# Lowering the attention scores in their PSUM bank with VectorE in 17 of 48 steps

**Profiler page.** How to read it: one execution, slowest core, us unless ns; L and a number is a source line. 1 busy time by engine, 2 the same in 40 slices (tenths; PEclk the granted TensorE clock), 3 DMA queues, 4 the chain that set the end, 5 groups by cost and what they waited for, 6 DMA issues and landing times.

```text
span 257.0 us, 3887 instructions; the slowest of 8 cores (252.0 to 257.0 us)
## 1 busy us (share of the span) xinstructions
PE 240.2 (93%) x1236; PEld 191.2 (74%) x1240; DVE 178.0 (69%) x285; ACT 144.4 (56%) x407; POOL 150.6 (59%) x159
## 2 busy tenths in 40 slices
PE   6499989986998999998999999999999999999995
PEld 4278778865886888886888877887687678587883
DVE  1579879756639886677776678997798672655743
ACT  4359656575574968627565553854378554345220
POOL 1069999956768999605867745677557956010000
PEclk9679999999899999999999999999999999999999
DMA  6999235044000000006999600409998899400001
GB/s 166 175 347 257 85 68 179 0 87 160 1 0 3 0 0 0 4 0 193 193 210 244 225 0 4 163 0 159 158 164 237 146 149 173 86 0 3 0 3 41
DMA packets 8451, 26.22 MB, mean 102 GB/s; under 512 B 1392, under 2 KB 2032, under 8 KB 6768
## 3 DMA queue, kind: packets, MB, share of 16 engines
q0 software_dynamic: 1152, 9.44, 22.2%
q1 hardware_dynamic: 7280, 16.54, 21.6%
HBM read 35.15 MB, written 0.26 MB: 138 GB/s over the span
## 4 chain that ended last, share of the span: by engine, by line
PE 70%; POOL 11%; DMA 6%; DVE 4%; issue 3%; ACT 3%; SPq 1%; DVEq 0%; POOLq 0%; ACTq 0%
PE banks L460 5%; PE banks L466 5%; PE banks L469 5%; PE banks L573 4%; PE banks L700 4%; PE banks L528 4%; PE banks L549 4%; PE banks L550 4%; PE banks L548 4%; PE banks L571 4%; PE banks L602 4%; PE banks L570 4%; PE banks L556 4%; DMA kv_plain<-in_wk 3%; DMA work_plain<-in_x 3%
## 5 line engine op out<-in xcount | busy, mean ns | idle before, releaser
L1049 POOL TENSOR_TENSOR work<-work_plain,work 128x512 fp32r<-128x512 f32 x48 | 63.1, 1320 | 33.6 <-ACT work L905 27.4
L902 ACT ACTIVATE work_plain<-banks 128x512 f32<-128x512 f32 x48 | 28.8, 600 | 36.5 <-PE banks L556 33.9
L1172 DVE TENSOR_REDUCE mx<-banks 128x1 f32<-128x512 f32 (+1 forms) x48 | 31.7, 686 | 17.6 <-PE banks L528 17.6
L460 PE MATMUL banks<-work 128*128 128x512 f32 x108 | 31.0, 408 | 1.1 <-ACT work L777 1.1
L466 PE MATMUL banks<-work 128*128 128x512 f32 x108 | 29.4, 392 | 0.0
L469 PE MATMUL banks<-work 128*128 128x512 f32 x108 | 29.2, 390 | 0.0
L905 ACT ACTIVATE work<-banks 128x512 fp32r<-128x512 f32 x48 | 28.7, 598 | 0.0
L992 POOL TENSOR_TENSOR work_plain<-work_plain 128x512 f32<-128x512 f32 x16 | 24.2, 1515 | 3.3 <-ACT work_plain L838 1.5
L1242 DVE TENSOR_TENSOR banks<-banks,work_plain 128x512 f32<-128x512 f32 x35 | 24.1, 687 | 0.8 <-ACT work_plain L902 0.6
L460 PEld LDWEIGHTS banks<-work 128*128 128x128 f32 x108 | 20.4, 196 | 5.0 <-issue 1.3
L466 PEld LDWEIGHTS banks<-work 128*128 128x128 f32 x108 | 20.6, 191 | 4.6
(11 more groups left out here) (154 smaller groups left out, 525.6 us busy)
## 6 DMA issues: line engine op xcount, KB each, us to landing
kv<-in_wexp POOLq DMA_DIRECT2D x6, 1152.0 KB, 19.3
kv_plain<-in_wq SPq DMA_DIRECT2D x4, 1024.0 KB, 7.9
work_plain<-in_wo SPq DMA_DIRECT2D x4, 1024.0 KB, 9.9
work<-in_wexp POOLq DMA_DIRECT2D x2, 1152.0 KB, 23.2
q_plain<-in_ctxt SPq DMA_DIRECT2D x8, 256.0 KB, 3.8
work_plain<-in_sw SPq DMA_DIRECT2D x1, 1536.0 KB, 28.0
kv_plain<-in_wk SPq DMA_DIRECT2D x4, 256.0 KB, 4.9
kv_plain<-in_wv SPq DMA_DIRECT2D x4, 256.0 KB, 8.5
```

What stands on the lines that cost most here:

```text
L460: pe.matmul(ps, high[:, c], weights[:, 0, c], start=(c == 0), stop=False)
L902: act.activation(p[:, s % RING], ps_s[s % RING], ACT.Exp, scale=SCALE).then_inc(p_done, 1)
L1049: pool.tensor_tensor(pl[:, s % RING], p[:, s % RING], ph[:, s % RING].bitcast(F32), ALU.subtract)\
L1172: dve.tensor_reduce(mx[:, g % 2, heads[0]:heads[1], c:c + 1].rearrange("p h a -> p (h a)"), ps_m[max_bank(j)][:, 0:count * n].rearrange("p ...
```

**Starting point.**

| what | value |
|---|---|
| median of 3 runs | 260.17 us |
| the profiled execution | 258.78 us |
| its span, slowest core (core 0) | 257.0 us |
| spans of the 8 cores | 252.0 to 257.0 us |
| TensorE busy | 240.2 us, 93% of the span |
| VectorE busy | 178.0 us, 69% |
| GpSimd busy | 150.6 us, 59% |
| ScalarE busy | 144.4 us, 56% |
| TensorE's share of the chain that ended last | 70% |
| the 48 shift matmuls (line 556) | first starts at 118.0 us, last at 214.5 us |

**Task.**

```python
q = _rope(_rms_norm((draft_hidden @ Wq.T).reshape(bsz, draft_len, H, HD)), ...)       # 16 heads
k = _rope(_rms_norm((kv_in @ Wk.T).reshape(bsz, total_len, KVH, HD)), ...)            # 4 groups
k = jnp.repeat(k, N_REP, axis=1)
v = jnp.repeat(v, N_REP, axis=1)
scores = jnp.einsum('bhqd,bhkd->bhqk', q, k) * SCALE
probs = jax.nn.softmax(scores, axis=-1)
attn = jnp.einsum('bhqk,bhkd->bhqd', probs, v)
return attn @ Wo.T
```

**Modification.** In 17 steps (tiles 6, 7, 11 of group 0; 5, 6, 7, 11 of groups 1 and 2; 2, 5, 6, 7, 9, 10, 11 of group 3) the fourth matmul is left out, and VectorE adds the negated maxima to the bank in place, before ScalarE reads it. The maxima are spread over all partitions once for each group by one matmul into `ps_gr`, and ScalarE copies them from there to SBUF. In a step of VectorE the new operation, which belongs to the tile two steps ahead, stands after the sum of the exponentials and before `add_head` and the maxima.

```diff
+VEC_SHIFT = ((6, 7, 11), (5, 6, 7, 11), (5, 6, 7, 11), (2, 5, 6, 7, 9, 10, 11))
+VEC_STEPS = tuple(g * KT + kt for g in range(KVH) for kt in VEC_SHIFT[g])
+MAX_SPREAD = 10
...
+        lowered_by = [oraw] + [kv_plain[:, 0, g % 2 * 512:(g % 2 + 1) * 512] for g in range(1, KVH)]
...
                     pe.matmul(ps_s[s % RING], kl[:, g, keys], q[:, g, 0], start=False, stop=False)
-                    pe.matmul(ps_s[s % RING], kh[:, g, keys], q[:, g, 1], start=False, stop=False)
+                    mm = pe.matmul(ps_s[s % RING], kh[:, g, keys], q[:, g, 1], start=False, stop=s in VEC_STEPS)
+                    if s in VEC_STEPS:
+                        mm.then_inc(s_mm, 1)
 
                 def shift(s):
 
                     g = s // KT
+                    if s in VEC_STEPS:
+                        return
                     pe.wait_ge(diagm_done, g + 1)
                     pe.matmul(ps_s[s % RING], minus[:, :], diagm[:, g % 2], start=False, stop=True).then_inc(s_mm, 1)
+
+                def spread_maxima(g):
+
+                    pe.wait_ge(diagm_done, g + 1)
+                    if g == 0:
+                        pe.wait_ge(v_low, KT)
+                    elif g == 1:
+                        pe.wait_ge(max_copied, 1)
+                    else:
+                        pe.wait_ge(x_added, REP * (g - 1))
+                    pe.matmul(ps_gr, minus[:, :], diagm[:, g % 2], start=True, stop=True).then_inc(max_spread, 1)
...
                 def sums(g):
 
                     pe.wait_ge(acc_done, (KT - 1) * (g + 1) - (g == KVH - 1))
+                    if g < KVH - 1:
+                        pe.wait_ge(max_copied, g + 2)
...
                     values(s)
+                    if s == 1:
+                        spread_maxima(0)
+                    elif kt == MAX_SPREAD and g + 1 < KVH:
+                        spread_maxima(g + 1)
...
-                    act.wait_ge(s_mm, s + 1)
+                    if s in VEC_STEPS:
+                        act.wait_ge(lowered, VEC_STEPS.index(s) + 1)
+                    else:
+                        act.wait_ge(s_mm, s + 1)
...
+                    if s == 2 or (kt == KT - 1 and g + 1 < KVH):
+                        spread = 0 if s == 2 else g + 1
+                        act.wait_ge(max_spread, spread + 1)
+                        if spread == 1:
+
+                            act.wait_ge(s_mm, KT)
+                        copy(lowered_by[spread], ps_gr).then_inc(max_copied, 1)
...
                                           p[:, s % RING], ALU.add).then_inc(acc_done, 1)
+                    if s + 2 in VEC_STEPS:
+                        dve.wait_ge(s_mm, s + 3)
+                        dve.wait_ge(max_copied, (s + 2) // KT + 1)
+                        dve.tensor_tensor(ps_s[(s + 2) % RING], ps_s[(s + 2) % RING], lowered_by[(s + 2) // KT], ALU.add)\
+                            .then_inc(lowered, 1)
                     if g and OUT_AT < kt <= OUT_AT + REP - (g == KVH - 1):
                         add_head(g - 1, kt - OUT_AT - 1)
```

More of the change, by code:

```diff
@@ L80 @@
 OUT_AT = 3
+VEC_SHIFT = ((6, 7, 11), (5, 6, 7, 11), (5, 6, 7, 11), (2, 5, 6, 7, 9, 10, 11))
+VEC_STEPS = tuple(g * KT + kt for g in range(KVH) for kt in VEC_SHIFT[g])
+MAX_SPREAD = 10
+assert min(VEC_SHIFT[0]) >= 5 and all(min(v) >= 2 for v in VEC_SHIFT)
 HALVES = tuple(slice(j * D // 2, (j + 1) * D // 2) for j in range(2))
@@ L322, in build @@
         part_sums = sem("part_sums")
+        max_spread, max_copied, lowered = sem("max_spread"), sem("max_copied"), sem("lowered")
         sw_high_done, sw_low_done = sem("sw_high_done"), sem("sw_low_done")
```

**Estimate beforehand.** The prediction took TensorE to bound the loop. Its terms, -3.0 us for matmuls saved, +4.4 for stalls and +0.4 for group 3's last tiles, summed to +1.8 us, so 262.0 us, with a range of 258.2 to 264.2.

**Outcome.** Run time went up by 2.0%.

The changed kernel takes 264.23 us (median of 4 runs, 263.79 to 266.33) against 260.0 us (median of 4, 258.09 to 262.14) for the kernel before: a ratio of 1.0204, with a 95% interval of 1.0116 to 1.0292. The ratio compares the means of the fast runs, 264.65 against 259.36 us; the 262.14 us of before counts as a slow run. The changed kernel is slower, by about 5.3 us (3.0 to 7.6); whether by more than 2% stays open. The profiled execution took 263.79 us.

What follows compares the result with a forecast made beforehand.

Steps and rivals of the forecast that it cites:

- What bounds the loop: In the loop TensorE is the bound, busy for all 27.00 us of both inner stretches; VectorE has 20.05 and 22.48.
- The saving: On TensorE in the loop, leaving out 17 shift matmuls and adding 4 spreading ones saves 13 x 0.23 = 3.0 us.
- the sum: For the whole kernel: -3.0 + 4.4 + 0.4 = +1.8 us.
- The place and number of the stalls: In steps 4 and 5 of groups 1 to 3, TensorE's projection waits for a head's addition: six stalls.
- The cost of a stall: At TensorE's projections: four stalls of about 0.8 us and two of 0.6, in all 4.4 us.
- The end of group 3: Last tiles of group 3, lowered in a row, may add 0.4 us through the longer way over ScalarE and GpSimd.
- ScalarE's copies: ScalarE's four copies of the spread maxima, 0.6 us each, fit into its idle time.
- the likeliest case: For the whole kernel's time: a result within 1% of the kernel before, chance 0.56.

**Why the prediction was right in its main mechanism and missed on the size.**

The main cause of the loss is an order on VectorE. A step is one tile of 128 keys; the attention loop is measured from its first score matmul to its last projection matmul, and it took 103.1 us before the change and 108.2 us after. In steps 4 and 5 of groups 1 to 3 the lowering (VectorE's subtraction of the maxima in the bank) stands ahead of the addition of a projected head. VectorE works in order, so the addition waits for scores that it doesn't need, and TensorE's next projection, which uses the same bank, waits for the addition. The proof is one swap: with the addition put ahead of the lowering, and every instruction kept, the loop fell from 108.2 us to 102.9 us, and the kernel from 264.2 to 259.5 us. With the six steps whose lowering stands there given back to the matmul instead, the loop took 103.7 to 103.8 us and the kernel 259.4 us.

The Trainium skill, "TensorE: Matmul & The Clock Gate", section "Architectural detail: the array is 16× 32×32, not 1× 128×128", says that VectorE's queue is strictly first in, first out. The trace agrees: VectorE idled for 0.22 us in front of the lowering in step 4 of group 1, although the head to be added had been ready since 151.00, and started the addition only behind it, at 152.34.

**What bounds the loop: right.** The prediction took TensorE as the bound, since it was busy throughout from 140 to 194 us. With only the four spreading matmuls added, the loop grew by 1.0 us, and four matmuls are 0.94 us.

**The saving: right in its price, wrong in its count.** It was put at 13 x 0.23 = 3.0 us, 17 matmuls less and 4 more. The change leaves out 18, since its list has 3 + 4 + 4 + 7 steps, and the trace has 30 shift matmuls instead of 48. So 14 were saved, 3.3 us at the measured 0.235. The steps whose scores VectorE lowers, and that hold no wait, are 0.23 to 0.25 us shorter in the trace, one matmul each, and the four spreads showed as steps 0.23 to 0.24 us longer. With the right count the sum would have been +1.6 us instead of +1.8.

**The place and number of the stalls: right.** Six waits were forecast at the projections of steps 4 and 5 of groups 1 to 3, and the trace has just these six at the projections, 4.5 us of idle time.

**The cost of a stall: the step that failed, together with the end of the loop.** The prediction put six stalls at 4.4 us, from 1.73 us between the start of the last score matmul and the projection, where 0.93 pass without a wait. Measured in step 4 of group 1, it was 151.30 to 153.23, or 1.93 us. The 0.20 us that are missing are the two hand-overs: 0.04 from TensorE's last score matmul to VectorE, and 0.15 from the end of the addition (153.08) to the start of the projection. Another 0.07 came behind the stall, where the projection kept TensorE for 0.53 us until the next scores (153.23 to 153.76) instead of the 0.46 before the change. That is 0.27 us for each stall and 1.6 us for six: they cost about 6.0 us, not 4.4, and the distances between the first score matmuls of these six steps, before and after, give 6.0 too. The idle time of 4.5 us that the profile gives is close to the forecast by chance. It is counted from the modelled end of the last matmul, 0.40 us after its start, where the next could have started after 0.23. Distances between starts show the whole loss.

The Trainium skill, on the same page and in the same section, says that TensorE can pull a weight load ahead of matmuls that are still running. Without a wait the trace agrees: the weight load of the projection starts at 152.81, together with the last value matmul, in step 4 of group 1 before the change. Where the projection waits for VectorE, its weight load starts at 153.20, 0.03 us ahead of its own matmul, so the wait also costs that lead. The 0.07 us behind the stall go with it; that it is their cause was not tested.

**The end of group 3: too small, and by another way.** The prediction allowed 0.4 us for the last tiles, through the longer way over ScalarE and GpSimd. The stretch from the value matmuls of tile 9 to those of tile 10 grew by 1.46 us. Only 0.18 of it is a wait for GpSimd, the way that was forecast; the rest is TensorE waiting for VectorE's last sum of exponentials. With tiles 9, 10 and 11 given back to the matmul the loop fell from 108.2 to 107.4 us, although three matmuls came back, and this wait was gone. VectorE had work without a gap from 215.66 to 220.25 us. Its load on average, 22.83 us of the 27 from 167 to 194 us, didn't show that. What hadn't been added up were its operations in the last steps.

**ScalarE's copies: right by themselves, not together with the lowerings.** They were forecast to fit into idle time. With the spreads and copies alone they cost 0.07 us. With the lowerings, the starts of groups 2 and 3 lost 0.3 and 0.6 us, a term that the prediction didn't have. There GpSimd's low part of the exponentials took 1.75 and 1.61 us instead of 1.30, while VectorE made a low part of feed-forward weights at the same time, and a value matmul waited for GpSimd. This way is read from the traces and was not tested by a run.

Together: the loop came out at +5.1 us where the sum was +1.8. The six stalls add 1.6, the end of the loop 1.1 (1.46 less the 0.4 allowed) and the starts of groups 2 and 3 0.9; the larger saving takes off 0.3. The measured 264.23 us lies just above the top of the range, 264.2. The direction forecast by the sum was the measured one, though the likeliest case had been called within 1%.

**What to carry to other kernels.**

When work moves to an engine with room on average, look at what stands behind it in that engine's order: an operation that must wait for fresh input belongs behind those whose input is ready and whose result somebody waits for. Price a new wait by distances between starts, with the hand-overs at both ends and the slower restart behind it: here they added 0.27 us to a stall of 0.8. And add up the receiving engine's work step by step, above all where the loop ends and its last result is needed at once.

**What the runs showed that was not expected.**

The place of one call decided over 5.3 us: with the same 18 lowerings the loop took 108.2 us with the lowering first and 102.9 us with the addition first. Even then, 14 matmuls less, worth 3.3 us, brought only 0.2 us against the 103.1 us before, and the kernel's ratio of 0.9974 (0.9936 to 1.0011) can't be told from 1. The end of the loop took 1.5 us of them, the starts of groups 2 and 3 0.9, and additions that still came a little late 0.7. The loop of this kernel repeats to 0.1 us over eight cores and their different starts, while whole runs of one kernel differ by 2.5 to 4 us, so that a loss of 1.0 us, the four spreading matmuls, could be read from one trace.
